# Second expert weights loaded as eight rows in one piece per partition, with the first layer's groups of units at a stride of eight

**Profiler page.** The page is one execution under the profiler, slowest core; times in us unless marked ns, Lnnn a source line. Parts: engine busy times, 40 slices in busy tenths (PEclk is TensorE's granted clock), DMA queues, the critical chain, the costliest instruction groups (busy, mean ns, idle before and its releaser), DMA issues. The chain is left out here.

```text
span 1385.8 us, 34977 instructions
## 1 busy us (share of the span) xinstructions
PE 1286.9 (93%) x10319; PEld 1049.0 (76%) x10319; DVE 767.7 (55%) x2394; ACT 668.5 (48%) x1636; POOL 703.6 (51%) x1171
## 2 busy tenths in 40 slices
PE   3899999999999999999999985989999899898897
PEld 2567777777777777777777754888888788788887
DVE  3467988889898988989898853111111111111111
ACT  3256666676766666666666651222323222222231
POOL 4236565666656566665756443334443343333343
PEclk9799999999999999999999996999999999999999
DMA  4546555555646555564655463989999999989993
GB/s 124 128 114 163 148 156 144 163 156 150 165 132 164 146 158 150 154 166 138 163 145 146 126 234 131 305 291 305 334 322 314 304 295 324 298 289 296 290 321 70
DMA packets 221917, 281.48 MB, mean 203 GB/s; under 512 B 17200, under 2 KB 190896, under 8 KB 221872
## 3 DMA queue, kind: packets, MB, share of 16 engines
q1 hardware_dynamic: 209584, 262.04, 62.2%
q0 software_dynamic: 12288, 18.88, 6.4%
HBM read 227.90 MB, written 52.43 MB: 202 GB/s over the span
## 5 line engine op out<-in xcount | busy, mean ns | idle before, releaser
L871 DVE TENSOR_REDUCE mx<-sm_ps 128x2 f32<-128x512 f32 x512 | 341.5, 683 | 67.2 <-PE sm_ps L462 66.7
L757 ACT ACTIVATE prob<-st_ps 128x512 f32<-128x512 f32 x512 | 293.1, 594 | 51.8 <-PE st_ps L472 48.6
L1230 POOL DMA_INDIRECT out<-prob,idx_out x64 | 102.9, 1608 | 257.6 <-DMA out<-prob,idx_out 185.4
L462 PE MATMUL sm_ps<-k_stack,q_stack 96*128 96x256 bf16 x1024 | 202.3, 280 | 8.9 <-DMA k_stack<-k_dram 7.2
L472 PE MATMUL st_ps<-q_stack,k_stack 98*128 98x256 bf16 x1024 | 196.9, 274 | 0.7 <-ACT prob L757 0.5
L829 ACT ACTIVATE prob<-sm_ps,b1c 128x128 f32<-128x128 f32 x256 | 73.1, 369 | 186.5 <-PE sm_ps L677 186.4
L829 ACT ACTIVATE prob<-st_ps,b1c 128x128 f32<-128x128 f32 x256 | 73.2, 369 | 178.3 <-PE st_ps L677 178.3
L485 PE MATMUL av_ps<-prob,v_ones 128*32 128x256 f32 x2048 | 138.6, 389 | 0.0
L462 PEld LDWEIGHTS sm_ps<-k_stack,q_stack 96*128 96x128 bf16 x1024 | 85.7, 101 | 58.7 <-issue 30.1
L677 PEld LDWEIGHTS sm_ps<-prob,w1r 128*128 128x128 f32 x1024 | 121.0, 194 | 2.5 <-DVE prob L1044 0.9
L677 PE MATMUL sm_ps<-prob,w1r 128*128 128x128 f32 x1024 | 121.3, 277 | 0.5 <-DVE prob L1044 0.5
(11 more groups left out here) (155 smaller groups left out, 2340.4 us busy)
## 6 DMA issues: line engine op xcount, KB each, us to landing
w1r<-in_L_ffn_w SPq DMA_DIRECT2D x64, 1024.0 KB, 7.3
w2r<-in_L_ffn_w SPq DMA_DIRECT2D x64, 1024.0 KB, 5.6
q_dram<-q_parts SPq DMA_DIRECT2D x32, 384.0 KB, 2.7
k_dram<-k_parts SPq DMA_DIRECT2D x32, 384.0 KB, 3.2
q_stack<-q_dram SPq DMA_DIRECT2D x64, 192.0 KB, 3.5
k_stack<-k_dram SPq DMA_DIRECT2D x64, 192.0 KB, 3.1
rows_dram<-rows SPq DMA_DIRECT2D x32, 320.0 KB, 2.3
xb<-in_x SPq DMA_DIRECT2D x32, 256.0 KB, 3.6
```

The costliest lines, as they stand in the source:

```text
L462: last = mm(sm_ps[h % 2][:, t], q_stack[p][0:ROWS, h, t * P:(t + 1) * P], k_stack[p][0:ROWS, h, :], start=True, stop=True)
L757: nc.scalar.activation(prob[quad % 2][:, s % 4], st_ps[s % 2][:], ACT.Exp, scale=float(HD) ** -0.5).then_inc(prob_s, 1)
L871: v.tensor_reduce(mx[b1_.parity][:, :, s], sm_ps[s % 2][:], AX.X, ALU.max).then_inc(mx_s, 1)
L1230: g.indirect_dma_start(out_rows[:, :], bass.IndirectOffsetOnAxis(ap=idx_out[p][:], axis=0), y[p], None, compute_op=ALU.add).then_inc(y_out ...
```

**Starting point.**

| | before |
|---|---|
| median of 3 runs | 1388.33 us (1387.42 to 1396.23) |
| profiled execution, its own time | 1387.57 us |
| profiled execution, span | 1385.8 us |
| PE / PEld busy | 1286.9 us (93%) / 1049.0 us (76%) |
| DVE / ACT / POOL busy | 767.7 us / 668.5 us / 703.6 us |
| HBM read / written | 227.90 MB / 52.43 MB |

**Computes.**

```python
def _L0_ffn_ref(x, gate_w, gate_b, w1, b1, w2, b2):
    D, H, E, K, C = 256, 1024, 64, 3, 128
    xf = x.reshape(-1, D)                                  # 8192 tokens
    logits = xf @ gate_w + gate_b
    top_l, top_i = jax.lax.top_k(logits, K)
    gates = jax.nn.softmax(top_l, axis=-1)
    fe, fg = top_i.reshape(-1), gates.reshape(-1)
    tok = jnp.repeat(jnp.arange(T), K)
    oh = jax.nn.one_hot(fe, E, dtype=jnp.int32)
    pos = (jnp.cumsum(oh, axis=0) * oh).sum(-1) - 1
    valid = pos < C                                        # 128 tokens per expert
    buf = jnp.zeros((E, C, D), x.dtype).at[fe, pos].set(xf[tok], mode='drop')
    h = jax.nn.gelu(jnp.einsum('ecd,edh->ech', buf, w1) + b1[:, None, :], approximate=False)
    y = jnp.einsum('ech,ehd->ecd', h, w2) + b2[:, None, :]
    rows = y[fe, jnp.minimum(pos, C - 1)] * (fg * valid.astype(x.dtype))[:, None]
    return jnp.zeros_like(xf).at[tok].add(rows).reshape(x.shape)

# x: (32, 256, 256), ctx: (32, 256, 192), all float32
x = x + cross_attention(layernorm(x), ctx, ...)            # 16 heads of 16
x = x + _L0_ffn_ref(layernorm(x), ...)
```

**Modification.** The second weights `w2[e]`, 1024 rows of 256 floats, were laid out so that partition p held rows p, 128+p, 256+p, ..., eight pieces of 1 KB. Now partition p holds rows 8p to 8p+7, one piece of 8 KB. So that a group of hidden units still meets its rows of `w2`, group j of the first layer consists of units j, 8+j, 16+j, ...: TensorE reads its 128 columns of `w1r` at a stride of eight floats, and the transposes of the first bias, done once, pick the same columns. The DMA of `w1r` is as before.

```diff
--- before.py
+++ after.py
@@ -420,7 +420,7 @@
                     wait(sp, y_p, e - RING + 1)
                     wait(sp, b2g_s, e - RING + 1)
                     settle(sp)
-                sp.dma_start(w2r[r][:], w2[e].rearrange("(j p) n -> p j n", p=P)).then_inc(w2_in[r], DMA)
+                sp.dma_start(w2r[r][:], w2[e].rearrange("(p j) n -> p j n", p=P)).then_inc(w2_in[r], DMA)
                 sp.dma_start(b2r[r][:], b2[e].partition_broadcast(P)).then_inc(w2_in[r], DMA)
 
             def load_group(use, final=False):
@@ -640,7 +640,7 @@
             pe.wait_ge(const_a, 2)
             for j in range(NJ):
                 last = tr(st_ps[0][:].rearrange("p a t -> p (a t)")[:, j * E:(j + 1) * E],
-                          b1n[:, j * P:(j + 1) * P], ident[0:E, 0:E])
+                          b1n.rearrange("e (p j) -> e j p", j=NJ)[:, j], ident[0:E, 0:E])
             last.then_inc(b1_p, 1)
 
             for c in range(NK):
@@ -675,7 +675,7 @@
                 for j in range(NJ):
                     for c in range(NK):
                         last = mm(h_ps[p][j // 4][:].rearrange("p a t -> p (a t)")[:, (j % 4) * CAP:(j % 4 + 1) * CAP],
-                                  w1r[r][:, c, j * P:(j + 1) * P], gxT[p][:, c, :], start=(c == 0), stop=(c == NK - 1))
+                                  w1r[r][:, c, :].rearrange("k (p j) -> k j p", j=NJ)[:, j], gxT[p][:, c, :], start=(c == 0), stop=(c == NK - 1))
                     if j % 4 == 3:
                         last.then_inc(h_p, 1)
```

**Predicted.** The prediction took scatter-adds, slowed by full DMA engines, to bound the expert stage, with PE (92% busy) soon the limit. A gain of 64 x 0.3 = 19 us took 1388 to 1369 us, range 1338 to 1452.

**Outcome.** The kernel now needs 13.6% more time.

| | before | after |
|---|---|---|
| median | 1390.51 us of 4 runs (1387.42 to 1396.23) | 1579.44 us of 4 runs (1578.51 to 1581.04) |
| ratio | | 1.136, 95% interval 1.132 to 1.141 |
| profiled span | 1385.8 us | 1577.4 us |
| PE / PEld busy | 1286.9 / 1049.0 us | 1517.5 / 1293.0 us |
| one expert between 1000 and 1300 us | 8.22 us | 11.19 us |

The kernel became 189 us slower.

A forecast was written before the change was run, and what follows sets the result against it.

The forecast's parts named there:

- The step that failed: First layer on TensorE: reading 120 columns costs some 55 ns per load; twice that should still hide behind the 112 ns pass.
- The rival: First layer: strided reading costs double, fully exposed, 64 x 1.0 = 64 us, near 1450 us; slower by over 1%: 0.34 overall.
- Load and matmul overlap: First layer on TensorE: weight loads overlap the matmuls, in passes of about 112 ns each.
- The gain by the DMA: Expert stage: longer pieces free 0.5 us of engine time, scatter and gather land sooner, 0.3 us per expert, 19 us.
- The milder rival: Expert stage: small scatter packets wait behind 8 KB pieces, 0.2 to 0.4 us per expert, near 1405; no separate chance.

**Why the prediction was wrong.**

**The cause.** The time went up by 189 us because TensorE read the first layer's weights at a stride of 32 bytes. A pass is one weight load with its matmul. The 32 passes per expert went from 3.57 to 7.54 us, or 112 to 235 ns each. Before, first layer, transposes and second layer needed 3.57 + 0.22 + 3.46 = 7.25 us of TensorE at full clock, of the 8.22 that an expert took, so it had 0.97 us of idle and slow-clock time; 3.95 us less these 0.97, times 64 experts, is 191 us. With the stride alone and the old DMA the kernel took 1581.49 us; with the new DMA alone it took 1.0005 times as long as before (0.9972 to 1.0038).

**The step that failed: the strided load was taken to hide behind the matmul.** The prediction took the column time of a weight load from the difference between a load of 128 columns (142 ns) and one of 8 (87 ns), 55 ns, doubled it, and compared 110 ns with a pass of 112. The size was wrong from the start: the strided load set a pass of 235 ns, more than twice the 110. Two kinds of lone loads, a transpose's identity and a narrow one, don't tell how long a load holds the array in a train of loads. The attention stage of the kernel before has such a train, eight loads of 128 contiguous float32 columns behind which the matmuls stream only 64 columns each, at a granted clock of 1.00 (timeline; start us, us):

```profile
302.07 1.00 PE L629 MATMUL wd_ps<-gw,turned 128*128 128x64 f32 x8
302.91 0.38 PE L462 MATMUL sm_ps<-k_stack,q_stack 96*128 96x256 bf16 x2
```

From one start to the next are 0.84 us, 105 ns a pass: half of the first layer's columns to stream, and nearly its 112 ns. So a contiguous load takes about as long as the first layer's matmul, not half as long, and anything that lengthens it shows. The Trainium skill, TensorE: Matmul & The Clock Gate, "LDWEIGHTS (loading the stationary operand)", gives about columns / 1.2 ns for a load, an estimate of 107 ns for 128 columns. The trace agrees with its 105. Twice the figure of the Trainium skill would be an estimate of 213 ns, nearer to the measured 235 than the 110 of the prediction.

**The rival named the mechanism and mis-sized it.** "Strided reading costs double and shows in full" was priced at 32 x 55 ns = 1.8 us per expert, less 0.8 us that it absorbs, near 1450 us. It was 3.95 us, less 0.97. In the timeline, which counts a layer to the end of its last matmul and so shows 0.16 us more than the chain of waits, the 32 passes took 3.73 us with contiguous columns, 3.92 at a stride of 2 floats, 7.52 at 4 and 7.67 at 8. The cost is a step between 8 and 16 bytes, not a slope. The Trainium skill, SBUF — State Buffer, "Door 1: The DMA port swizzle", says that consecutive accesses to one 16-byte line get full bandwidth and that at least two hits per line are needed. The runs agree: 3.92 us with two columns to a line, 7.52 us with one. No other stride was run, so they don't show apart that the line is the reason. The same section of the Trainium skill counts a stride of up to 4 fp32 as free. At a stride of 4 floats the kernel took 1571.5 us, so there the measurement decides, and only the stride of 2 was nearly free.

**Load and matmul overlap, as assumed.** That part held: with strided loads in the second layer, whose matmuls stream 217 ns, a pass took 247 ns and not the 345 of a sum, and the kernel 1396.95 us beside 1395.59. A pass costs about the longer of the two. The prediction's error was in believing the load the shorter.

**The gain by the DMA did not come.** The step "longer pieces save about 15% of the second weights' time, so scatter-adds land sooner, 19 us" failed too. In the kernel with the new DMA alone the weight queue's packets fell from 53378 to 20599 in 300 us, but its share of the engines only from 80.0 to 77.0%, about 4% of its time per byte, or 9% of the second weights' part. The scatter-adds landed in 7.0 us in both, and a gain of 19 us, a ratio of 0.986, lies outside the interval. The milder rival, small scatter packets that wait behind the long pieces, did not come either, by the same 7.0 us. The 4.5 us of the changed kernel come mostly from its slower pace, in which fewer bytes are asked for in the same time (DMA share 0.70): with the stride alone and the old pieces they landed in 5.1 us. Nothing is gained by it, as TensorE then waits for no transfer at all. The Trainium skill, DMA: Bandwidth & Descriptors, "Specifications", puts the smallest transfer for line rate at 512 B; pieces of 1 KB that lose only a few per cent to pieces of 8 KB agree.

**What held.** TensorE was the engine with little to spare (0.7 us idle of 8.22), the DMAs that bring the weights were not on the chain of waits, and the eight permuted bias transposes, done once, cost next to nothing: their weight loads took 1.0 us in all where they took 0.9.

**What to carry to other kernels.**

A layout that gives a DMA longer pieces can hand a stride to TensorE: compare what each side gains and pays. To price a weight load, take it from a train of loads whose matmuls stream few columns (105 ns a pass here), and not from lone loads (55 ns by their difference). Here pieces from 1 KB to 8 KB were worth nothing in time, and 4-byte columns 16 or 32 bytes apart doubled passes with 128 streamed columns. If a stride is needed, keep two columns within 16 bytes (8-byte stride: 5% of the layer), or put it on the operand whose matmul streams long enough to cover the load (256 columns: 247 ns for 217).

**What the runs showed of the hardware beyond this.**

**Idle time of TensorE can cost more than itself.** In the kernel before, TensorE was idle for 3 us before the transposes at 1109 us, waiting for a gather. Windows of that stretch (window, its us, busy us and instructions of PE, PEld, DVE, ACT and POOL, then granted clock as a share of 2.4 GHz, DMA share, GB/s):

```profile
1105.50:1109.00 3.50, 0.53 (x5) 0.34 (x4) 0.00 (x0) 1.14 (x4) 0.35 (x1) 1.00 1.00 320
1109.00:1112.00 3.00, 2.98 (x8) 2.51 (x9) 0.42 (x1) 0.00 (x0) 2.18 (x5) 0.50 1.03 364
...
1118.00:1121.80 3.80, 3.80 (x22) 3.39 (x21) 0.43 (x1) 1.14 (x4) 1.54 (x4) 1.00 1.11 357
```

The granted clock was 0.50 (1.2 GHz) after the wait, and the second layer took 4.86 us instead of 3.46; the next one, at 1.00 (2.4 GHz), took 3.47. So a wait of 3 us cost 4.4. In the windows of the changed kernel between 900 and 1500 us TensorE never idles and the clock stays at 1.00, which is part of the 0.97 us per expert that the slower passes absorbed.

**A busy TensorE can still lose its clock.** With strided loads and only 64 of the 128 token columns streamed per matmul of the first layer, the engine was 100% busy by the records, yet the granted clock averaged 0.75 between 900 and 1500 us, and the second layer behind took 5.72 us instead of 3.46. The strided first layer took 7.51 us although the clock fell from 1.00 to 0.50 within it, as long as with 128 columns at 1.00 throughout: the clock slowed the matmuls that stream, not the passes that the strided loads pace. The kernel took 1735.73 us with less arithmetic than the one that took 1579.44.
